# Two score pairs of layer 0 moved ahead of layer 1's attention, and values computed two pairs at a time

**Profiler page.** One profiled execution on the slowest core, in us unless ns is written; L12 is line 12 of the kernel. 1 busy time (PEld: TensorE's weight loads), 2 busy tenths in 40 slices (PEclk: granted clock), 3 DMA queues, 4 the chain that ended last, 5 costly groups with the idle time before them and its releaser, 6 DMA issues.

```text
span 2642.9 us, 59390 instructions
## 1 busy us (share of the span) xinstructions
PE 2440.2 (92%) x18926; PEld 1807.0 (68%) x18926; DVE 1683.3 (64%) x4474; ACT 1587.9 (60%) x4337; POOL 1594.1 (60%) x1846
## 2 busy tenths in 40 slices
PE   7999999999999999999999999999999999999577
PEld 5677776667777666777766667777666777766335
DVE  6666665666566666666665666666566666666674
ACT  4665565666556666655665665566566655666444
POOL 2666666666556656666675666667666665665505
PEclk9999999999999999999999999999999999999699
DMA  4000000000000000000000000000000000000201
GB/s 158 7 10 9 9 9 9 9 6 3 9 9 9 9 9 9 0 9 9 9 9 9 9 0 9 9 9 9 9 9 0 9 9 9 9 9 10 50 0 56
DMA packets 34519, 36.95 MB, mean 14 GB/s; under 512 B 2804, under 2 KB 32964, under 8 KB 34500
## 3 DMA queue, kind: packets, MB, share of 16 engines
q1 hardware_dynamic: 34500, 36.71, 4.7%
HBM read 29.36 MB, written 7.34 MB: 14 GB/s over the span
## 4 chain that ended last, share of the span: by engine, by line
POOL 53%; issue 33%; PE 8%; DVE 2%; ACT 1%; POOLq 1%; DMA 0%; DVEq 0%; ACTq 0%; SPq 0%
POOL prob L1371 14%; POOL f1w_room L1371 13%; POOL krs L1394 9%; POOL qrs L1412 4%; POOL room L1386 3%; POOL room L1383 2%; POOL room L1389 2%; POOL st L1360 2%; POOL room L1397 2%; PE ps L377 1%; PE pt L387 1%; PE ps L309 1%; PE ps L623 1%; POOL xbo L1364 1%; POOL st L1359 1%
## 5 line engine op out<-in xcount | busy, mean ns | idle before, releaser
L957 DVE TENSOR_REDUCE nmx<-ps 112x2 f32<-112x750 f32 x512 | 479.9, 937 | 301.7 <-PE ps L377 301.5
L1371 POOL TENSOR_TENSOR prob<-prob,rinv 112x375 f32<-112x375 f32 x512 | 405.0, 813 | 193.3 <-DVE rinv L971 187.8
L1371 POOL TENSOR_TENSOR f1w_room<-f1w_room,rinv 112x375 f32<-112x375 f32 x512 | 403.8, 812 | 100.5 <-DVE rinv L971 94.0
L687 ACT ACTIVATE room<-ps 128x375 f32<-128x375 f32 (+2 forms) x512 | 246.5, 494 | 291.4 <-PE ps L309 291.4
L687 ACT ACTIVATE probT<-pt 125x336 f32<-125x336 f32 x512 | 231.1, 451 | 175.5 <-PE pt L387 172.3
L377 PE MATMUL ps<-kT,q 64*112 64x375 f32 x1024 | 235.7, 549 | 88.9 <-ACT prob L726 54.2
L948 DVE COPY probT<-pt 125x336 f32<-125x336 f32 x512 | 253.7, 495 | 89.6 <-PE pt L387 83.6
L387 PEld LDWEIGHTS pt<-ident,prob 112*125 112x125 f32 x1536 | 202.2, 197 | 137.1 <-issue 72.4
L387 PEld LDWEIGHTS pt<-ident,f1w_room 112*125 112x125 f32 x1536 | 195.5, 189 | 115.3 <-issue 40.5
L1394 POOL TENSOR_TENSOR krs<-krs,nhalf 125x48 f32<-125x48 f32 x32 | 256.9, 8029 | 0.0
L387 PE MATMUL pt<-ident,prob 112*125 112x112 f32 x1536 | 251.3, 300 | 0.0
(11 more groups left out here) (240 smaller groups left out, 5171.9 us busy)
## 6 DMA issues: line engine op xcount, KB each, us to landing
ctok<-in_ctx SPq DMA_DIRECT2D x32, 375.0 KB
xin<-in_x SPq DMA_DIRECT2D x32, 112.0 KB, 5.3
x_rows<-x SPq DMA_DIRECT2D x32, 112.0 KB, 1.9
out<-probT SPq DMA_DIRECT2D x8, 448.0 KB, 3.2
room<-x_rows SPq DMA_DIRECT2D x1, 2576.0 KB, 13.9
stage<-in_f1w SPq DMA_DIRECT2D x2, 1024.0 KB, 5.4
stage<-in_wk SPq DMA_DIRECT2D x1, 1024.0 KB, 8.4
stage<-in_wv SPq DMA_DIRECT2D x1, 1024.0 KB, 10.8
```

The lines of the kernel that those rows point to most:

```text
L687: return act.activation(dst, src, ACT.Copy)
L957: top = dve.tensor_reduce(nmx[:, g:g + 2], ps[0:T, i:i + 2, 0:S], AX_X, ALU.max, negate=True)
L1371: pool.tensor_tensor(prob(p, n), prob(p, n), rinv[:, g:g + 1].to_broadcast([T, S]), ALU.mult).then_inc(s["normed"], 1)
```

**Timings so far.**

| what | value |
|---|---|
| median of 3 runs | 2646.24 us |
| the profiled execution's own time, and its span | 2644.65 us, 2642.9 us |
| TensorE busy | 2440.2 us, 92% of the span |
| VectorE busy | 1683.3 us, 64% |
| ScalarE busy | 1587.9 us, 60% |
| GpSimd busy | 1594.1 us, 60% |
| mean granted TensorE clock | 0.976 of full speed |

**Reference program.**

```python
x = x + cross_attention_0(layernorm(x), ctx)   # 16 heads of 64, softmax(q k / 8) v, Wo, bias
x = x + ternary_ffn(layernorm(x))              # 8-bit rows, ternary weights, 1024 wide, depthwise conv, silu
x = x + cross_attention_1(layernorm(x), ctx)   # 16 heads of 16, RMS norm and rotary on q and k, softmax, Wo
x = x + int8_ffn(layernorm(x))                 # scales over the whole tensor, so it runs after all batches
```

**Change tried.** The 16 pairs of a body are numbered 0 to 15 in a new order (`pair_of`): layer 0's pairs 0 and 1 of the next batch, then layer 1's pairs 0 to 7 of this batch, then layer 0's pairs 2 to 7. An `OPENING` part (layer 0 of the first batch) and a `CLOSING` part (layer 1 of the last) have 8 pairs each. On TensorE the scores of pair 0 stand behind the transpose of `xn2`, those of pair 1 behind the transposes of the query, and those of pair 2 (layer 1's first) ahead of the last value projection, which now goes to a bank of `pa`. On VectorE the maxima of pairs 0 and 1 come ahead of the rotary and ahead of the sum of the query's squares. Layer 0's value products come two pairs together. Layer 1's output has a tile `oT1` of its own; its product with `wo1` stands behind the third `kv1_proj` and goes to a bank of `ps`, and the five `x3_step`s stand together at the end of the attention on VectorE.

```diff
+        oT1 = sb("oT1", [P, DC, T])
...
+            return (ps[0:SK, 1, :], ps[0:SK, 2, :], ps[0:SK, 3, :], ps[0:SK, 3, :], pt[0:SK, 1, :], pa[0:SK, 0, :])[i]
+
+        OPENING, MIDDLE, CLOSING = range(3)
+
+        def pair_of(i, part):
+
+            if part == OPENING:
+                return 0, i
+            if part == CLOSING:
+                return 1, i
+            if i < AHEAD:
+                return 0, i
+            return (1, i - AHEAD) if i < AHEAD + PAIRS else (0, i - PAIRS)
+
+        def at(i, part, b):
+
+            return i if part == OPENING else b * G + (PAIRS + i)
...
+            def attention(part, b):
+
+                count = G if part == MIDDLE else PAIRS
+                for i in range(count):
+                    if part != OPENING and pair_of(i + AHEAD, part) == (1, HT):
+                        pe.wait_ge(s["q1_sb_act"], b + 1)
+                    if i + AHEAD < count:
+                        scores(i + AHEAD, part, b)
+                    if part == MIDDLE and i == 0:
+                        pe.wait_ge(s["q1_sq"], b + 1)
+                        v0_proj(b + 1, [5])
+                    if part == MIDDLE and i == 1:
+                        pe.wait_ge(s["v0_sb"], b * 6 + 11)
+                    if i >= 1:
+                        turn(i - 1, part, b)
+                    if part == MIDDLE and i == AHEAD + 1:
+                        pe.wait_ge(s["v0_sb"], b * 6 + 12)
+                    if part == MIDDLE and pair_of(i - 3, part) == (0, HT):
+                        pe.wait_ge(s["o_sb"], b * 3 + 3)
+                    if i >= 3 and i % 2 == 1 and pair_of(i - 3, part)[0] == 0:
+                        values0(i - 3, part, b)
+                        values0(i - 2, part, b)
+                    if i >= 3 and pair_of(i - 3, part) in ((1, 0), (1, 2), (1, 4), (1, 6)):
+                        values1(i - 3, part, b)
+                    if part != CLOSING and i >= count - 2:
+                        k = 0 if part == OPENING else b + 1
+                        if i == count - 2:
+                            pe.wait_ge(s["exped"], at(count - 1, part, b))
+                        kv1_proj(k, i - (count - 2))
+                if part != CLOSING:
+                    pe.wait_ge(s["exped"], at(count, part, b))
+                    kv1_proj(k, 2)
+                if part == MIDDLE:
+                    wo1_product(b)
+                turn(count - 1, part, b)
+                if part == CLOSING:
+                    values1(PAIRS - 2, part, b)
+                    wo1_product(b)
+                else:
+                    values0(count - 2, part, b)
+                    wo0_product(k, 0)
...
-                    last = pe.matmul(ps[0:T, 0, 0:D], hqT[:, j, :], f0w2[:, j, :], start=(j == 0), stop=(j == FC - 1))
+                    last = pe.matmul(pt[0:T, 0, 0:D], hqT[:, j, :], f0w2[:, j, :], start=(j == 0), stop=(j == FC - 1))
...
+                    pe.wait_ge(s["q0_sb"], b * 2 + 3)
+                    scores(0, MIDDLE, b)
...
-                    pe.wait_ge(s["v0_sb"], b * 6 + 11)
+                    pe.wait_ge(s["v0_sb"], b * 6 + 10)
                     pe.wait_ge(s["q0_sb"], b * 2 + 4)
-                pe.wait_ge(s["q1_sb"], b + 1)
-                for p in range(AHEAD):
-                    scores(p, 1, b)
-                if not last_batch:
-                    v0_proj(b + 1, [5])
-                for p in range(PAIRS):
-                    if p + AHEAD == HT:
-                        pe.wait_ge(s["q1_sb_act"], b + 1)
-                    if p + AHEAD < PAIRS:
-                        scores(p + AHEAD, 1, b)
-                    elif not last_batch:
-                        scores(p + AHEAD - PAIRS, 0, b + 1)
-                    if p == 1 and not last_batch:
-                        pe.wait_ge(s["v0_sb"], b * 6 + 12)
-                    if p >= 1:
-                        turn(p - 1, 1, b)
-                    if p >= 3 and p % 2 == 1:
-                        values1(p - 3, b)
-                if last_batch:
-                    turn(PAIRS - 1, 1, b)
-                    values1(PAIRS - 2, b)
+                    scores(1, MIDDLE, b)
+                    pe.wait_ge(s["q1_sb"], b + 1)
+                else:
+                    pe.wait_ge(s["x3_ready"], b + 1)
+                    pe.wait_ge(s["q1_sb"], b + 1)
+                    for i in range(AHEAD):
+                        scores(i, CLOSING, b)
...
+            def attention(part, b):
+                count = G if part == MIDDLE else PAIRS
+                k = 0 if part == OPENING else b + 1
+                for i in range(count):
+                    if part == OPENING and i in (2, 4, 6):
+                        ternary(1, i // 2 + 1)
+                    if i + AHEAD < count:
+                        row_max(i + AHEAD, part, b)
+                    if i + 1 < count:
+                        row_sum(i + 1, part, b)
+                    if i >= 1:
+                        turned(i - 1, part, b)
+                if part != CLOSING:
+                    k1_squares(k, 0)
+                    k1_squares(k, 1)
+                turned(count - 1, part, b)
+                if part != CLOSING:
+                    k1_squares(k, 2)
+                    dve.wait_ge(s["k1_sq"], k * KT + KT)
+                    dve.tensor_scalar(krs[:, 1, :], krs[:, 0, :], 1.0 / DH1, RMS_EPS, ALU.mult, ALU.add)\
+                        .then_inc(s["k1_var"], 1)
+                if part == MIDDLE:
+                    for n in range(5):
+                        x3_step(n, b)
...
+                    row_max(0, MIDDLE, b)
...
+                if not last_batch:
+                    row_sum(0, MIDDLE, b)
 
                 dve.wait_ge(s["q1T_ready"], b + 1)
                 dve.tensor_tensor(q1[:, 0, :, :], pt[:, 0, 0:T].unsqueeze(1).to_broadcast([P, 4, T]),
                                   mask1[:].unsqueeze(2).to_broadcast([P, 4, T]), ALU.mult).then_inc(s["q1_sb"], 1)
+                if not last_batch:
+                    row_max(1, MIDDLE, b)
                 dve.wait_ge(s["q1_sq"], b + 1)
                 link(dve.tensor_reduce(qrs[:, 0, :], qsq.rearrange("p (h e) -> p h e", e=DH1), AX_X, ALU.add))
                 dve.tensor_scalar(qrs[:, 1, :], qrs[:, 0, :], 1.0 / DH1, RMS_EPS, ALU.mult, ALU.add)\
                     .then_inc(s["q1_var"], 1)
...
+                if not last_batch:
+                    exps(0, MIDDLE, b)
...
-                exps(0, 1, b)
-                if not last_batch:
+                if not last_batch:
+                    exps(1, MIDDLE, b)
                     v0_copy(b + 1, [5])
-                exps(1, 1, b)
...
-                for n in range(3):
+                part = CLOSING if last_batch else MIDDLE
+                for n in range(2):
                     query_root(n)
-                attention(b, 1, pairs=range(0, 1))
+                attention(part, b, 1 if part == MIDDLE else 0, 2)
+                query_root(2)
+                attention(part, b, 2, 3)
                 query_root(3)
-                attention(b, 1, pairs=range(1, PAIRS))
+                attention(part, b, 3, G if part == MIDDLE else PAIRS)
```

More of the change, by code:

```diff
@@ L266, in _, with next_inputs, store_rows @@
             load_w(stage[0][:], A["f1w2"].rearrange("(c p) n -> p c n", p=P), "f1w2_in")
[L268 to L275, removed]
-                sp.dma_start(x3_dram[b], x3[:]).then_inc(s["x3_out"], 16)
-            with sp.Fori(0, B - 1) as b:
-                batch(b, False)
+            def next_inputs(k):
+                sp.wait_ge(s["cT_ready"], k * DC)
+                load_ctx(k)
+                sp.wait_ge(s["xn0_ready"], k)
+                sp.wait_ge(s["xbo_ready"], k)
+                load_x(k)
+            def store_rows(b):
+                sp.wait_ge(s["x3_ready"], b + 2)
+                sp.dma_start(x3_dram[b], x3[:]).then_inc(s["x3_out"], 16)
+            next_inputs(1)
+            with sp.Fori(0, B - 2) as b:
+                next_inputs(b + 2)
+                store_rows(b)
+            store_rows(B - 2)
             x3_rows = x3_dram.rearrange("b t d -> t b d")
@@ L291, in _ @@
             load_rows(EARLY, B - CH)
-            batch(B - 1, True)
+            store_rows(B - 1)
             sp.wait_ge(s["x3_out"], 16 * B + 16)
@@ L314, in ctx_transpose @@
                 pe.wait_ge(s["ctx_in"], k * 16 + 16)
+                if loop:
+                    pe.wait_ge(s["x3_ready"], k)
                 for c, slot in ((0, 3), (1, 0)):
@@ L364, in q0_proj, with scores @@
                 last.then_inc(s["q0_ready"], 1)
-            def scores(p, layer, b, first=False):
-                if p >= 2 or (layer == 0 and not first):
-                    pe.wait_ge(s["exped"], pair_at(p - 1, layer, b))
+            def scores(i, part, b):
+                layer, p = pair_of(i, part)
+                if part != OPENING or i >= 2:
+                    pe.wait_ge(s["exped"], at(i - 1, part, b))
                 for n in range(2):
@@ L428, in wo1_product @@
```

(182 more changed lines are left out.)

68 lines of the change are left out of this document (24 added, 44 removed).

**Effect.** Change in run time: -4.8%.

The changed kernel took 2521.17 us (median of 4 runs, 2520.35 to 2522.76) against 2649.11 us for the kernel before (4 runs, 2645.09 to 2654.72): a ratio of 0.9516, 95% interval 0.9496 to 0.9537, or 128 us less.

What follows compares the result with a forecast made beforehand. TensorE was taken to bound the loop, waiting only at the entry into the attention. The entry's 68 us and the joined values' 9 us gave 2646 - 77 = 2569 us, taken as 2571 us, between 2546 and 2606.

Steps and rivals of the forecast that it cites:

- Waits at the entry: TensorE's entry into the attention: waits fall from 3.1 to about 0.9 us a batch, 2.2 us in each of 31 bodies, 68 us.
- Putting the second maxima ahead of the sum of the query's squares: VectorE at the entry: the maxima of pair 1, 0.94 us, stand ahead of the sum of squares, counted against the gain.
- Joined values: Layer 0's values on TensorE: joining removes three changes of matmul group a body, 0.3 us a body, 9 us.
- The price of a change of group: TensorE: the first group after a change takes 0.10 us more than the next.
- The x3 steps in VectorE's idle time: Ahead of the context's low parts: five operations, some 1.8 us together, fall into VectorE's idle time.
- The delay that the forecast feared on the other side: Maxima and x3 steps delay query and key projection some 3.5 us a body; about 2677 us; slower by over 0.5%: 0.03.

**Why the prediction fell short.**

The forecast was 2571 us with a range from 2546 to 2606 us; measured were 2521 us. A body is one pass of the loop, 75.74 us before and 72.36 us after at full clock. Direction and mechanism of the main term were right: the kernel before is bound by TensorE, which waits almost only at the entry into the attention, and the scores of two layer 0 pairs fill those waits. That TensorE is the bound, though the chain of the page before put 53% on GpSimd, is shown by runs that changed TensorE's work or waits alone: joining its value products in the kernel before shortened a body by 0.72 us, and one wait put into the changed kernel, 2.54 us more of waits a body, lengthened it by 2.50 us. The measured gain of 128 us has three parts, of which one was left out of the forecast and two were too small.

- **Waits at the entry: 2.2 us a body predicted, 2.91 us measured.** The forecast counted three kinds of waits, for the copy of xn2T, for the masked query and for one group of exponentials, 3.1 us a batch; a wait of 0.40 us for the other group of exponentials brings it to 3.44 us. It left 0.9 us standing for the chain of maxima, roots and exponentials, and 0.53 us stood. Putting the second maxima ahead of the sum of the query's squares was booked as a cost of 0.94 us. Undoing this together with the new place of the last value projection made the body 0.73 us longer and the kernel 29 us slower (2550.27 us), so the two moves together are a gain; what the maxima's place does alone no run shows.
- **Joined values: 0.3 us a body predicted, about 0.7 us measured.** The price of a change of group was read from another kind of matmul, 0.10 us. Two groups of 12 value matmuls take 1.44 to 1.46 us and one of 24 takes 1.30 us, and transposes that are followed directly by a projection release TensorE after 0.68 instead of 0.84 us. Alone in the kernel before, the joins shorten the body by 0.72 us; taken out of the changed kernel they cost 0.64 us a body, 19.6 us in all.
- **The x3 steps in VectorE's idle time: as predicted, no wait.** The five take 2.06 us together (1.8 us in the forecast) ahead of the context's low parts, VectorE is then idle for 0.53 us more, and the key projection behind starts without a wait. The delay that the forecast feared on the other side, of the query and of the key projection, did not come.
- **TensorE's clock: 0 us predicted, 23 us measured in the profiled runs.** This is the step that was missing. The forecast took all bodies to be alike. In 12 of 30 bodies of before, TensorE got 1.2 instead of 2.4 GHz for 3.4 to 10 us behind the waits of the entry. Filling these waits in the kernel before with matmuls that nobody reads took every such stretch out of the loop (the kernel still took 2644.77 us, as the fillers made each body 0.65 us longer). Adding a single wait of 2.75 us to the changed kernel brought them into 23 of 30 bodies and the time back to 2650.42 us, though its body is 0.9 us shorter than that of before at full clock. The Trainium skill, "TensorE: Matmul & The Clock Gate", section "What's actually happening", says that a hardware block sets the array's clock by how busy TensorE has been recently; the two runs agree with that. The profiled execution of before was among its faster ones, so in the median the clock is worth more, some 28 us by my estimate (23 us and the 5 us from 2644.65 to the median of 17 executions, 2650.06 us, where the granted clock is lower too).

In the measured outcome, then, the main cause is the removal of 2.9 us of waits a body from the engine that bounds the loop, about 87 us over 30 bodies, and 23 us come with it because TensorE keeps its clock. The joined values account for the rest, about 19 us. The parts add up to a little more than the total: in sum a body lost 3.38 us, not 2.91 + 0.64 = 3.55; about 0.2 us are given back, most of it by layer 1's first transposes that stand behind GpSimd's product (a group of 1.18 us, where the third group of transposes took 1.04 us before). Even without the clock, 31 bodies x 3.38 us = 105 us would have come to 2541 us, below the range: both terms that were counted came out too low, and the range around their sum left no room for that.

Open is what exactly makes a given body lose its clock. The joins alone, put into the kernel before, halved the number of such bodies with the same waits (6 of 30, not 12). That is hardly chance between executions: the mean granted clock was 0.980 to 0.983 in four of them and 0.970 to 0.977 in 17 of the kernel before. No run separates whether it is the shorter body or the order of the groups.

**What to carry to other kernels.**

Where one engine bounds a loop, a wait of it is worth more than its length if it also costs clock: look at the granted clock body by body, not at the page's slices, before summing. Independent work that is needed later anyway, here two pairs of the next batch's scores, belongs into the waits of a dependent chain, and within the chain the operation that frees the next bank comes ahead of one whose result has slack: two such moves were worth 29 us together here. And price a change of matmul group from the very kinds that stand side by side.

**What the runs showed of the hardware.**

Waits that are each below 1 us were enough for half clock: in one body of the kernel before, waits of 0.81, 0.82 and 0.89 us, with work of 3.1 and 0.9 us between them, stood ahead of 10 us at 0.50 of the clock. In 12 of 30 bodies it came to this; the other 18 had waits of the same length and kept the full clock. The half clock goes on while TensorE is fully busy, so that each such stretch of before costs 1.1 to 4.1 us beyond the waits themselves. In the changed kernel with one wait of 2.75 us and one of 0.32 us put at the entry, it came in more bodies (23 of 30) than with the five waits of 3.44 us in sum before (12 of 30); with two waits of 1.38 us in sum, when the two small moves at the entry (the second maxima ahead of the squares, layer 1's first scores ahead of the last value projection) were undone, in 4 of 30; with 0.53 us in none.

The spread between executions follows the granted clock: over 17 executions of the kernel before the time rose by 17 us as the clock fell from 0.977 to 0.970. It is 10 us with the wait put in and 12 us with the small moves undone, but 2 to 5 us in the three kernels whose loop stays at full clock (the changed kernel, the same with values one pair at a time, and the kernel before with its waits filled).
